# A two-layer graph network: source marks spread by a DMA instead of matrix products, edge projections in two row blocks of the array

## The chip, the cores and the metric

The kernel runs on one core of a Trainium2 chip. That core has a matrix engine (PE, with a separate row for its weight loads, PEld), a vector engine (DVE), a scalar engine (ACT), GpSimd (POOL) and a sync engine (SP), and DMA queues that SP, ACT and POOL issue to. The metric is the device time of one execution in microseconds. A change of 0.2% is 6.2 us here.

## The reference

The graph has 6250 nodes with 64 features and 206,250 directed edges, sorted by destination; edge `e` goes from node `src[e]` to node `dst[e]` and has 16 features for the first layer and 64 for the second. Cut to what matters:

```python
h   = relu(layernorm(x))                                  # layer 0
msg = relu(h[src] + edge_attr_16 @ W_edge.T + b_edge)
agg = segment_sum(msg, dst)
h   = batchnorm((h + agg) @ W1.T + b1)
x   = x + relu(h) @ W2.T + b2
H   = relu(layernorm(x))                                  # layer 1
Y   = relu(concat(H[src], edge_attr_64) @ M_W.T + M_b)
Z   = segment_sum(Y, dst)
out = x + relu(concat(H, Z) @ U_W.T + U_b)
```

Each layer therefore gathers a node's row for every edge, adds the projected edge features, takes relu and sums over the edges of a destination.

## The kernel before

**Tiles and groups.** The edges lie in 1645 tiles of 128, and 47 tiles make a batch. Of each batch 31 tiles go through buckets and 16 are *plain*. A plain tile's node rows are fetched by POOL, one indirect DMA for a tile (L783, `gather_plain`). The edges of a bucket tile are first moved, by another indirect DMA of POOL (L753, `scatter`), to slots of a table in DRAM (`edge_store`), so that a row of that table holds edges whose source lies in a known column of nodes. One row of `edge_store` holds the edge's projection for layer 0, two marks (its source's place in the column, and its destination) and the projection for layer 1. The 34 groups of buckets are read back 128 by 50 at a time. In SBUF the node rows are then picked by matrix products on PE (L1217, `gather`) with a 0/1 matrix that says which edge has which source. This matrix is what the change makes in another way.

**A turn of layer 0.** `dense_turn(m)` runs on PE, ACT and DVE: the bucket group `m+1` in 7 units of 8 columns (the last has 2), called u = 0 to 6, then the plain tiles of batch `m` in two units, v = 0 and 1. For each unit PE gathers, DVE adds the edge part (L1640) and compares destinations with a row of numbers (L1631, a `tensor_tensor` of two operands in SBUF, 128x1024), ACT takes relu (L940), and PE sums the messages by destination (L1229). In the same turn the batch `m+3` is prepared: PE projects its edge features (L1164), ACT moves them to `stage` (L895 and L898), and DVE ranks edges within their columns (L1522 to L1571) and writes the slots where POOL is to scatter them (`slot_idx`, L1571). POOL's iteration `m` is 16 gathers for the plain tiles of batch `m`, then 31 scatters for batch `m+3`. Layer 1 gathers the same edges again; it has no scatters, and its 0/1 matrices are read back from `src_store`, in which layer 0 kept them.

**The order of the work.** Each engine's instructions are written out in order in the code and tied by counting semaphores, with no scheduler. SP's queue issues the loads of edge features (L491), the zeros that a later group's table needs (L541, `edge_store<-zeros`), the loads of a bucket group (L545) and the stores of the 0/1 matrices (L564); before a bucket group is loaded, SP waits until all its scatters have landed (`group_landed`). ACT and SP wait in order, so a DMA stands behind whatever is ahead of it. POOL's gathers are paced by semaphores, so that they don't run ahead of the dense loop.

**The marks before.** For half a unit (4 columns) PE repeats the marks on every partition by four products with the identity (L1199, `spread_marks`) into a bank of `ps_b`. ACT copies them to SBUF (L927, `copy_spread`). DVE compares them with the partition's number (L1616, `match_src`, `tensor_scalar` on 125x512 bf16 values) into one of two slots of `src_match`, and SP stores each unit (L564), 7 stores a group. DVE writes a slot only after its store two units earlier has landed (L1616's wait on `src_stored`).

**The projections before.** `w_both` is 80x128: the 16x64 weights of layer 0 at the upper left and the 64x64 weights of layer 1 at the lower right. One product of 80 rows by 128 columns gives a tile's projections for both layers in one bank of `ps_p`. One activation takes four tiles out of it.

## Time and profile before

| What | us |
| --- | --- |
| Median of 3 runs (range) | 3103.34 (3102.07 to 3105.71) |
| The profiled execution: its own time | 3098.54 |
| Its span from first to last instruction | 3096.7 |
| POOL busy (75% of the span) | 2321.7 |
| PE busy (64%) | 1987.3 |
| DVE busy (49%) | 1524.2 |
| ACT busy (31%) | 958.1 |

The profile is one execution, and engines are busy while an instruction of theirs runs. The busy time of POOL is that of its instructions; the data of an indirect DMA land later. A duration in a row is in microseconds unless it is marked ns, and "<-" behind an idle time names what ended it. "issue" means that nothing in the profile was waited for. L753 is line 753 of the kernel before.

### The profile page before, as it was taken

The page shows a single profiled execution, that of the slowest core. Times are in us where ns is not written, and L with a number is a line of the kernel's source. Part 1 is how long each engine was busy: PE and PEld are TensorE (multiplying, and loading weights), DVE is VectorE, ACT ScalarE, POOL GpSimd, SP SyncE. Part 2 cuts the span into 40 slices and gives each one's busy share as a digit, 9 for nine tenths or more (in the row PEclk, how much of TensorE's full clock was granted, in tenths as well). Part 3 has the DMA queues.
Part 4 walks back from the last instruction along what each step waited for, and adds up shares of the span by engine and source line. Part 5 has one row for each costly group of instructions (what it writes and reads, how often), then busy time and mean ns, then how long its engine had stood idle before and what let it go on. Part 6 is the DMA issues. An engine that isn't in the chain of part 4 may idle for free.

```text
span 3096.7 us, 74535 instructions
## 1 busy us (share of the span) xinstructions
PE 1987.3 (64%) x25733; PEld 1776.7 (57%) x25733; DVE 1524.2 (49%) x2604; ACT 958.1 (31%) x2153; POOL 2321.7 (75%) x2185
## 2 busy tenths in 40 slices
PE   4676765666566766567757665665477767667672
PEld 4566664666555655556656555565456656556562
DVE  6554353445434453344434453345377656666562
ACT  2432332333323332233323333233343222222220
POOL 5777777777777777777777777777357777777774
PEclk9876676767767676676676777677588878878785
DMA  8786667766577666766577665764578878788761
GB/s 274 208 215 201 178 170 184 207 189 181 162 197 211 179 174 172 207 197 185 163 189 213 182 175 163 209 167 126 119 181 210 200 181 200 194 188 199 184 155 45
DMA packets 708077, 567.83 MB, mean 183 GB/s; under 512 B 495468, under 2 KB 609376, under 8 KB 703384
## 3 DMA queue, kind: packets, MB, share of 16 engines
q1 hardware_dynamic: 628632, 403.50, 51.5%
q0 software_dynamic: 69440, 107.94, 12.1%
q10 hardware_dynamic: 9792, 53.18, 4.8%
q8 instruction: 180, 2.95, 0.4%
q14 instruction: 33, 0.27, 0.0%
HBM read 296.23 MB, written 268.18 MB: 182 GB/s over the span
## 4 chain that ended last, share of the span: by engine, by line
POOL 36%; PE 18%; DMA 17%; issue 15%; SPq 5%; DVE 5%; ACT 2%; POOLq 1%; DVEq 0%; ACTq 0%
POOL gathered_rows L783 19%; POOL edge_store L753 18%; DMA src_store<-arena 10%; PE ps_p L1164 6%; PE ps_w L1229 5%; PE ps_r L1217 3%; SPq L564 3%; DMA side<-attr 2%; DMA edge_store<-side,slot_idx 2%; DMA gathered_rows<-node_table_l,plain_slot 2%; PE ps_b L1199 1%; SPq L491 1%; DMA arena<-edge_store 1%; ACT arena L927 1%; DVE arena L1631 1%
## 5 line engine op out<-in xcount | busy, mean ns | idle before, releaser
L783 POOL DMA_INDIRECT gathered_rows<-node_table_l,plain_slot x1116 | 1186.9, 1064 | 355.8 <-issue 321.1
L753 POOL DMA_INDIRECT edge_store<-side,slot_idx x1054 | 1127.1, 1069 | 341.2 <-issue 328.8
L1164 PE MATMUL ps_p<-w_both,side 80*128 80x128 f32 x3228 | 624.2, 361 | 503.4 <-DMA side<-attr 426.4
L1229 PE MATMUL ps_w<-arena 128*64 128x128 f32 (+1 forms) x9040 | 720.0, 315 | 287.0 <-ACT window L935 281.3
L940 ACT ACTIVATE arena<-arena 128x512 f32<-128x512 f32 (+1 forms) x616 | 366.5, 595 | 1657.1 <-PE ps_w L1229 804.6
L1164 PEld LDWEIGHTS ps_p<-w_both,side 80*128 80x128 f32 x3228 | 562.3, 265 | 532.2 <-issue 485.6
L1229 PEld LDWEIGHTS ps_w<-arena 128*64 128x64 f32 x9040 | 569.0, 170 | 352.1 <-ACT window L935 212.3
L1631 DVE TENSOR_TENSOR arena<-par,dst_rel 128x1024 f32<-128x1024 f32 (+1 forms) x476 | 526.2, 1105 | 237.4 <-PE ps_w L1229 234.0
L1616 DVE TENSOR_SCALAR arena<-arena,iota_p 125x512 bf16<-125x512 bf16 (+1 forms) x442 | 163.7, 388 | 805.7 <-DMA src_store<-arena 534.7
L1217 PE MATMUL ps_r<-tab,arena 125*128 125x64 bf16 x5100 | 275.5, 212 | 197.5 <-DVE arena L1616 164.5
L1217 PEld LDWEIGHTS ps_r<-tab,arena 125*128 125x128 bf16 x5100 | 234.3, 111 | 253.2 <-issue 185.6
L1640 DVE TENSOR_TENSOR arena<-ps_r,arena 128x512 f32<-128x512 f32 (+1 forms) x476 | 297.1, 624 | 20.1 <-PE ps_r L1217 17.0
L927 ACT ACTIVATE arena<-ps_b 125x512 bf16<-125x512 f32 (+1 forms) x442 | 239.3, 578 | 52.6 <-PE ps_b L1199 51.9
L1199 PE MATMUL ps_b<-ident_b,marks_b 128*125 128x128 bf16 x1700 | 221.7, 270 | 7.2 <-ACT dst_rel L921 7.2
L895 ACT ACTIVATE side<-ps_p 128x512 f32<-128x512 f32 (+1 forms) x272 | 157.1, 578 | 215.1 <-PE ps_p L1164 214.6
L1199 PEld LDWEIGHTS ps_b<-ident_b,marks_b 128*125 128x125 bf16 x1700 | 175.7, 178 | 7.8 <-issue 6.5
L1654 DVE TENSOR_TENSOR arena<-gathered_rows,side 128x512 f32<-128x512 f32 x70 | 48.4, 691 | 209.5 <-DMA gathered_rows<-node_table_l,plain_slot 200.8
L907 ACT ACTIVATE plain_e<-ps_p 128x512 f32<-128x512 f32 x140 | 82.6, 596 | 120.9 <-PE ps_p L1164 117.1
L1654 DVE TENSOR_TENSOR arena<-gathered_rows,plain_e 128x512 f32<-128x512 f32 x70 | 48.1, 687 | 144.6 <-ACT plain_e L907 118.2
L1217 PE MATMUL ps_r<-tab,ranking 125*128 125x64 bf16 x2550 | 110.0, 205 | 8.8 <-DVE tab L1482 6.8
L1631 DVE TENSOR_TENSOR arena<-par,plain_rel 128x576 f32<-128x576 f32 x140 | 105.5, 753 | 16.6 <-PE ps_w L1229 11.9
L1217 PEld LDWEIGHTS ps_r<-tab,ranking 125*128 125x128 bf16 x2550 | 94.9, 106 | 29.4 <-issue 20.0
(123 smaller groups left out, 1143.3 us busy)
## 6 DMA issues: line engine op xcount, KB each, us to landing
edge_store<-zeros SPq DMA_DIRECT2D x34, 3300.0 KB
arena<-edge_store SPq DMA_DIRECT2D x34, 1650.0 KB
src_store<-arena SPq DMA_DIRECT2D x204, 256.0 KB
side<-attr SPq DMA_DIRECT2D x172, 256.0 KB
arena<-edge_store SPq DMA_DIRECT2D x34, 1056.0 KB
arena<-edge_store SPq DMA_DIRECT2D x34, 594.0 KB
plain_store<-plain_e SPq DMA_DIRECT2D x35, 512.0 KB
side<-plain_store SPq DMA_DIRECT2D x35, 512.0 KB
```

The lines of the kernel that those rows point to most:

```text
L753: pool.indirect_dma_start(out=store, in_=stage[:, c, i, :], in_offset=None, out_offset=bass.IndirectOffsetOnAxis(ap=slot_idx[:, s, t + i:t ...
L783: pool.indirect_dma_start(out=rows[s][:, i, :], out_offset=None, in_=table[layer], in_offset=bass.IndirectOffsetOnAxis(ap=plain_slot[:, s, ...
L895: act.activation(stage[:, c, 0:nt, :].rearrange("p t (l r) -> p t l r", l=2)[:, :, :, 0:D], ps_p[(s + 1 + c) % 2][:, 0:nt * P].rearrange(" ...
L927: act.activation(spread_src[0:NODE_P, (p + i // 2) % 2, i % 2, 0:nt * P], ps_b[(p + i) % 2][0:NODE_P, 0:nt * P], ACT.Copy).then_inc(copied, 1)
L940: act.activation(msg[:, slot, 0:nt, :], pre[:, slot, 0:nt, :], ACT.Relu).then_inc(d.relu_done, 1)
L1164: last = pe.matmul(ps_p[bank][:, i * P:(i + 1) * P], attr_buf[:, slot, e:e + P], w_both[:, :], start=True, stop=True)
L1199: last = pe.matmul(ps_b[(p + i) % 2][0:NODE_P, t * P:(t + 1) * P], marks_b[:, p, j + t:j + t + 1].broadcast_to([P, NODE_P]), ident_b[:, :] ...
L1217: last = pe.matmul(ps_r[slot][:, to:to + D], match, tab[:, j + t, k, :], start=(k == 0), stop=(k == 2))
L1229: mm = pe.matmul(ps_sum[t % 2][:, 0:width], msg[:, slot, t, :], dst_match[:, slot, t, 0:width], start=(first and t <= 1), stop=(last and t ...
L1616: dve.tensor_scalar(src_match[0:NODE_P, slot, i % 2, 0:nt * P], spread_src[0:NODE_P, slot, i % 2, 0:nt * P], iota_p[0:NODE_P, 1:2], None, ...
L1631: dve.tensor_tensor(dst_match[:, slot, 0:nt, 0:width], iota[:, 0:width].unsqueeze(1).broadcast_to([P, nt, width]), rel.unsqueeze(2).broadc ...
L1640: dve.tensor_tensor(pre[:, slot, 0:nt, :], ps_r[(p + u) % 2][:, 0:nt * D].rearrange("p (t d) -> p t d", d=D), edge[p][:, j:j + nt, at:at + ...
```

## The change

**Marks.** The marks of group `m+2` are read at unit 4 of turn `m`. PE turns them by one product with the identity to 50 rows of 128 (`turn_marks`, into partitions 64 to 113 of the bank `ps_c`). ACT copies these rows to SBUF and stores them in DRAM as one row of 6400 numbers (`store_marks`). From there two DMAs on ACT's queue write this row to all 128 partitions: `spread_early` the first 24 columns (128 times 6144 B, 768 KB) behind unit 6, and `spread_late` the other 26 (832 KB) at the start of the next turn. DVE compares in place, a whole unit (1024 values) at a time: 7 comparisons for a group, of which those of units 0 and 1 come behind the plain units and none stands ahead of unit 1. SP stores a group's matrices in two pieces rather than seven. No comparison waits for a store; the spreads wait for those of the group before in the same buffer.

**Projections.** A tile's 16 features of layer 0 now stand on partitions 64 to 79 and its 64 features of layer 1 on 0 to 63. They are projected by two products of 64 columns each, the first into a bank of `ps_b`, the second into `ps_p`; two activations of 256 values a partition replace one of 512.

**POOL's pacing.** The gathers wait for steps of the destination sums (`scattered`) rather than for halves of the mark products. POOL issues as many DMAs as before, in the same order.

The diff, cut to its core (the counts of semaphores that change with it are left out):

```diff
+EARLY_UNITS = 3
+EARLY = EARLY_UNITS * UNIT
+LATE = NODE_COLS - EARLY
...
-PAIR_HALVES = (-1, 0, 1, 1, 2, 2, 3, 4)
+PAIR_STEPS = (-4, -3, -3, -2, -2, -1, -1, 0)
...
+MARKS_READ = 4
+MARKS_TURNED = 10
+MATCHED_AT = {0: 2, 2: 3, 3: 4, 4: 5, 5: 6}
...
+src_early = [cols(arena, at, EARLY * P // 2).bitcast(BF16), src_rest[:, 0:EARLY * P]]
+src_late = src_rest[:, EARLY * P:]
+def src_cols(p, u):
+    j, nt = UNITS[u]
+    return src_early[p][:, j * P:(j + nt) * P] if u < EARLY_UNITS else src_late[:, (j - EARLY) * P:(j - EARLY + nt) * P]
...
-    def store_src(g, p, u):
...
-        sp.wait_ge(src_matched, halves(g, min(2 * u + 1, NH - 1)))
+    def store_src(g, p, k):
+        sp.wait_ge(src_matched, units(g, (EARLY_UNITS, NU)[k] - 1))
...
-        sp.dma_start(src_store[bass.ds(g, 1), :, j * P:(j + nt) * P].rearrange("a p e -> (a p) e"),
-                     src_match[:, slot, :, :].rearrange("p h e -> p (h e)")[:, 0:nt * P]).then_inc(src_stored[slot], 16)
+        sp.dma_start(src_store[bass.ds(g, 1), :, (0, EARLY * P)[k]:(EARLY * P, NODE_COLS * P)[k]].rearrange("a p e -> (a p) e"),
+                     (src_early[p], src_late)[k]).then_inc(src_stored[k], 16)
...
-    for u in range(NU):
-        store_src(0, 0, u)
-        if u in (1, 2):
-            sp.wait_ge(projected, FIRST_LOADS // NQ * len(CHUNKS) + 2 * (u - 2))
-            load_attr(AHEAD, *QUARTERS[u - 1], u - 1)
-        if u == 3:
-            keep_acc(0)
+    store_src(0, 0, 0)
+    for q in range(2):
+        sp.wait_ge(projected, FIRST_LOADS // NQ * len(CHUNKS) + 2 * (q - 1))
+        load_attr(AHEAD, *QUARTERS[q], q)
+    keep_acc(0)
+    store_src(0, 0, 1)
...
-        for u in range(NU):
-            store_src(m + 1, 1 - s, u)
-            if u == 1 and not (isinstance(m, int) and m + 2 >= NB):
-                next_edges(m, s)
-            if more and u in (2, 3, 4, 5):
-                load(m, (2, 3, 4, 5).index(u) + 2)
-            if u == 4:
-                next_plain_idx(0, n, s)
-            if u == 3 and more and more_fill:
-                sp.wait_ge(filled[s], n * 16 + 32)
-                sp.sem_inc(sp_released, 1)
-                fill(m + (AHEAD + 1), s)
+        store_src(m + 1, 1 - s, 0)
+        if not (isinstance(m, int) and m + 2 >= NB):
+            next_edges(m, s)
+        if more:
+            for q in (2, 3):
+                load(m, q)
+        if more and more_fill:
+            sp.wait_ge(filled[s], n * 16 + 32)
+            sp.sem_inc(sp_released, 1)
+            fill(m + (AHEAD + 1), s)
+        if more:
+            load(m, 4)
+        next_plain_idx(0, n, s)
+        if more:
+            load(m, 5)
+        store_src(m + 1, 1 - s, 1)
         for q in range(2):
             load(m + 1, q if not isinstance(m, int) or m + 1 <= LAST_PREPARED else NQ + q)
         store_plain(m)
...
-                    pool.wait_ge(bcast_done, halves(m + 1, PAIR_HALVES[i // 2]))
+                    pool.wait_ge(dense_sems[0].scattered, after_step(m, PAIR_STEPS[i // 2]))
...
+    act.dma_start(w_rows[EDGE_DIM[1]:KD, :], params[0:EDGE_DIM[0], PARAMS["w_edge"]]).then_inc(w_landed, 16)
+    act.dma_start(w_rows[0:EDGE_DIM[1], :], params[0:EDGE_DIM[1], PARAMS["m_edge"]]).then_inc(w_landed, 16)
...
-        act.activation(stage[:, c, 0:nt, :].rearrange("p t (l r) -> p t l r", l=2)[:, :, :, 0:D],
-                       ps_p[(s + 1 + c) % 2][:, 0:nt * P].rearrange("p (t l d) -> p t l d", l=2, d=D),
-                       ACT.Copy).then_inc(evacuated_n, 1)
+        for at, bank in ((0, ps_b), (D + 2, ps_p)):
+            act.activation(stage[:, c, 0:nt, at:at + D], by_tile(bank[(s + 1 + c) % 2][:, 0:nt * D]), ACT.Copy).then_inc(evacuated_n, 1)
...
+        for half, banks in enumerate((ps_b, ps_p)):
+            act.activation(plain_e[:, half, t:t + nt, :], by_tile(banks[bank][:, 0:nt * D]), ACT.Copy).then_inc(plain_staged, 1)
...
-    def copy_spread(g, p, i):
-        nt = HALVES[i][1]
-        act.wait_ge(bcast_done, halves(g, i))
-        act.activation(spread_src[0:NODE_P, (p + i // 2) % 2, i % 2, 0:nt * P], ps_b[(p + i) % 2][0:NODE_P, 0:nt * P],
-                       ACT.Copy).then_inc(copied, 1)
+    def store_marks(g):
+        act.wait_ge(turn_done, g + 1)
+        act.wait_ge(marks_stored, g * 16)
+        act.sem_inc(act_released, 1)
+        act.activation(marks_turned[:, :], marks_ps, ACT.Copy).then_inc(marks_copied, 1)
+        act.wait_ge(marks_copied, g + 1)
+        act.sem_inc(act_released, 1)
+        act.dma_start(mark_rows[bass.ds(g, 1), :].rearrange("a (j e) -> (a j) e", e=P), marks_turned[:, :]).then_inc(marks_stored, 16)
...
+    def spread_early(g, p, used=True):
+        act.wait_ge(marks_stored, g * 16 + 16)
+        act.sem_inc(act_released, 1)
+        if used:
+            act.wait_ge(dense_sems[0].gathered, units(g - 2, EARLY_UNITS - 1))
+            act.sem_inc(act_released, 1)
+            act.wait_ge(src_stored[0], (g - 2) * 16 + 16)
+            act.sem_inc(act_released, 1)
+        act.dma_start(src_early[p], mark_rows[bass.ds(g, 1), 0:EARLY * P].broadcast_to([P, EARLY * P]))\
...
+    def spread_late(g, used=True):
+        if used:
+            act.wait_ge(dense_sems[0].gathered, units(g - 1, NU - 1))
+            act.sem_inc(act_released, 1)
+            act.wait_ge(src_stored[1], (g - 1) * 16 + 16)
+            act.sem_inc(act_released, 1)
+        act.dma_start(src_late, mark_rows[bass.ds(g, 1), EARLY * P:].broadcast_to([P, LATE * P])).then_inc(late_spread, 16)
...
-            if layer == 0:
-                for i in range(2 * u + 2, min(2 * u + 4, NH)):
-                    copy_spread(m + 1, p, i)
+            if layer == 0 and u == 0:
+                spread_late(m + 1)
+            if layer == 0 and u == MARKS_READ and not last:
+                read_meta(0, m + 2, n + 1, s)
+            if layer == 0 and u == MARKS_READ + 1 and not last:
+                store_marks(m + 2)
...
-            if v == 1 and not last:
-                read_meta(layer, m + 2, n + 1, s)
+            if layer == 1 and v == 1 and not last:
+                read_meta(1, m + 2, n + 1, s)
+            if layer == 0 and v == 0 and not last:
+                spread_early(m + 2, s)
...
-            if layer == 0 and v == 1 and not last:
-                for i in range(2):
-                    copy_spread(m + 2, s, i)
...
-            last = pe.matmul(ps_p[bank][:, i * P:(i + 1) * P], attr_buf[:, slot, e:e + P],
-                             w_both[:, :], start=True, stop=True)
+            pe.matmul(ps_b[bank][:, i * D:(i + 1) * D], attr_buf[EDGE_DIM[1]:KD, slot, e:e + P],
+                      w_rows[EDGE_DIM[1]:KD, :], start=True, stop=True)
+            last = pe.matmul(ps_p[bank][:, i * D:(i + 1) * D], attr_buf[0:EDGE_DIM[1], slot, e:e + P],
+                             w_rows[0:EDGE_DIM[1], :], start=True, stop=True)
...
-    def spread_marks(g, p, i):
-        d, (j, nt) = dense_sems[0], HALVES[i]
-        if i == 0:
-            pe.wait_ge(d.meta_done, g * 2 + 2)
-        pe.wait_ge(copied, halves(g, i))
-        for t in range(nt):
-            last = pe.matmul(ps_b[(p + i) % 2][0:NODE_P, t * P:(t + 1) * P],
-                             marks_b[:, p, j + t:j + t + 1].broadcast_to([P, NODE_P]), ident_b[:, :],
-                             start=True, stop=True)
-        last.then_inc(bcast_done, 1)
+    def turn_marks(g, p):
+        pe.wait_ge(dense_sems[0].meta_done, g * 2 + 2)
+        if not (isinstance(g, int) and g == 0):
+            pe.wait_ge(marks_copied, g)
+        pe.matmul(marks_ps, marks_b[:, p, :], ident_b[:, :], start=True, stop=True).then_inc(turn_done, 1)
...
-        if layer == 0:
...
-    def match_src(g, gn, p, i):
...
-        dve.wait_ge(copied, halves(g, i) + 2)
-        if i % 2 == 0 and not (isinstance(gn, int) and src_stores(gn, p, u) == 0):
-            dve.wait_ge(src_stored[slot], src_stores(gn, p, u) * 16)
-        dve.tensor_scalar(src_match[0:NODE_P, slot, i % 2, 0:nt * P], spread_src[0:NODE_P, slot, i % 2, 0:nt * P],
+    def match_src(g, gn, p, u):
+        if u == 0:
+            dve.wait_ge(early_spread[p], gn * 16 + 16)
+        if u == EARLY_UNITS:
+            dve.wait_ge(late_spread, g * 16 + 16)
+        dve.tensor_scalar(src_cols(p, u)[0:NODE_P, :], src_cols(p, u)[0:NODE_P, :],
                           iota_p[0:NODE_P, 1:2], None, ALU.is_equal).then_inc(src_matched, 1)
...
-            if layer == 0:
-                for i in range(2 * u + 2, min(2 * u + 4, NH)):
-                    match_src(g, gn, p, i)
+            if layer == 0 and u in MATCHED_AT:
+                match_src(g, gn, p, MATCHED_AT[u])
             if more and u == 0:
                 match_columns(m + AHEAD, 1 - s)
             bucket_step(layer, g, p, u, at + u, (par + u) % 2)
...
-            if layer == 0 and v == 1 and not last:
-                for i in range(2):
-                    match_src(m + 2, n + 1, s, i)
             plain_step(layer, n, s, v, at + (NU + v), (par + NU + v) % 2)
+        if layer == 0 and not last:
+            for u in range(2):
+                match_src(m + 2, n + 1, s, u)
```

The first place is SP's queue around the first group of layer 0, the rows after the two loads of bucket groups. Before:

```order
L545 DMA arena<-edge_store 128x50x66 x2
L564 DMA src_store<-arena 128x1024 x2
L491 DMA side<-attr 16x1024
L491 DMA side<-attr 64x1024
L564 DMA src_store<-arena 128x1024
L491 DMA side<-attr 16x1024
L491 DMA side<-attr 64x1024
L564 DMA src_store<-arena 128x1024
L581 DMA acc_kept_l<-acc 64x6250
L564 DMA src_store<-arena 128x1024 x2
L564 DMA src_store<-arena 128x256
```

In the changed kernel the same place reads (line numbers are its own; L573 is the store of the matrices):

```order
L556 DMA arena<-edge_store 128x50x66 x2
L573 DMA src_store<-arena 128x3072
L502 DMA side<-attr 16x1024
L502 DMA side<-attr 64x1024
L502 DMA side<-attr 16x1024
L502 DMA side<-attr 64x1024
L590 DMA acc_kept_l<-acc 64x6250
L573 DMA src_store<-src_rest 128x3328
```

Seven stores have become two, one ahead of the loads of edge features and one behind them all.

The second place is DVE in the first turn of layer 0, from the ranking within columns (L1545, L1552) to the first step behind unit 1 (L1557). Before:

```order
L1545 TENSOR_TENSOR ranking<-col_copies,col_loc 128x16
L1552 TENSOR_REDUCE ranking<-equal 128x16
L1552 TENSOR_REDUCE ranking<-equal 128x2x8
L1552 TENSOR_REDUCE ranking<-equal 128x4x4
L1552 TENSOR_REDUCE ranking<-equal 128x8x2
L1616 TENSOR_SCALAR arena<-arena,iota_p 125x512 x2
L1640 TENSOR_TENSOR arena<-ps_r,arena 128x512
L1631 TENSOR_TENSOR arena<-par,dst_rel 128x1024
L1557 TENSOR_TENSOR ranking<-ps_p,ranking 128x31x50
```

In the changed kernel:

```order
L1575 TENSOR_TENSOR ranking<-col_copies,col_loc 128x16
L1582 TENSOR_REDUCE ranking<-equal 128x16
L1582 TENSOR_REDUCE ranking<-equal 128x2x8
L1582 TENSOR_REDUCE ranking<-equal 128x4x4
L1582 TENSOR_REDUCE ranking<-equal 128x8x2
L1669 TENSOR_TENSOR arena<-ps_r,arena 128x512
L1660 TENSOR_TENSOR arena<-par,dst_rel 128x1024
L1587 TENSOR_TENSOR ranking<-ps_p,ranking 128x31x50
```

The two comparisons of marks (L1616) between the ranking and unit 1 are gone, so that L1640 of unit 1 (now L1669) stands right behind the ranking.

The third place is ACT at the end of that turn, from the last chunk's edge features to the relu of the first plain unit and the marks of the next group. Before:

```order
L895 ACTIVATE side<-ps_p 128x6x64
L898 ACTIVATE side<-marks 128x3x2
L927 ACTIVATE arena<-ps_b 125x256
L940 ACTIVATE arena<-arena 128x512
L940 ACTIVATE arena<-arena 128x128
L907 ACTIVATE plain_e<-ps_p 128x4x2x64 x2
L940 ACTIVATE arena<-arena 128x512
L920 ACTIVATE marks_b<-arena 128x50
L921 ACTIVATE dst_rel<-arena,minus_base 128x50
L907 ACTIVATE plain_e<-ps_p 128x4x2x64 x2
L927 ACTIVATE arena<-ps_b 125x512 x2
L940 ACTIVATE arena<-arena 128x512
```

In the changed kernel (L938 and L941 are `store_marks`, L952 is `spread_early`):

```order
L907 ACTIVATE side<-ps_b 128x3x64
L907 ACTIVATE side<-ps_p 128x3x64
L908 ACTIVATE side<-marks 128x3x2
L938 ACTIVATE marks_turned<-ps_c 50x128
L941 DMA mark_rows<-marks_turned 50x128
L974 ACTIVATE arena<-arena 128x512
L974 ACTIVATE arena<-arena 128x128
L952 DMA arena<-mark_rows 128x3072
L918 ACTIVATE plain_e<-ps_b 128x256
L918 ACTIVATE plain_e<-ps_p 128x256
L918 ACTIVATE plain_e<-ps_b 128x256
L918 ACTIVATE plain_e<-ps_p 128x256
```

The copies of spread marks are gone, reading the marks has moved ahead of these rows, and two DMAs stand in ACT's queue, with the waits that they bring; an activation of 512 values has become two of 256.

## Rows read from the trace of the kernel before

The rows stand in groups, in the order in which the prediction comes to them.

**Rows 1.** Windows: length; busy us PE, PEld, DVE, ACT, POOL; clock; DMA share.

```profile
22.10:2203.00 2180.90, 1409.72 (x15701) 1273.13 (x15699) 959.49 (x1774) 705.12 (x1643) 1688.86 (x1612) 0.71 0.67 186
2203.00:2270.40 67.40, 33.97 (x168) 26.99 (x169) 36.34 (x74) 30.26 (x42) 6.65 (x7) 0.59 0.43 95
2270.40:3066.70 796.30, 523.80 (x9730) 457.50 (x9728) 506.78 (x700) 219.50 (x462) 625.09 (x558) 0.80 0.78 185
```

**Rows 2.** Waits of POOL: waited for, total, times, longest.

```profile
POOL edge_store L753 <- issue: 328.8, 1013, 20.5
POOL gathered_rows L783 <- issue: 321.1, 1053, 0.3
```

**Rows 3.** Timeline, DVE, turn 9: start, length, operation.

```profile
704.75 1.76 DVE L1525 TENSOR_TENSOR ranking<-par,col_loc 128x1550 bf16<-128x1550 f32 x1
706.43 0.68 DVE L1640 TENSOR_TENSOR arena<-ps_r,arena 128x512 f32<-128x512 f32 x1
707.03 1.22 DVE L1631 TENSOR_TENSOR arena<-par,dst_rel 128x1024 f32<-128x1024 f32 x1
...
709.15 0.83 DVE L1552 TENSOR_REDUCE ranking<-equal 128x16 f32<-128x256 bf16 x4
709.90 0.79 DVE L1616 TENSOR_SCALAR arena<-arena,iota_p 125x512 bf16<-125x512 bf16 x2
710.61 0.68 DVE L1640 TENSOR_TENSOR arena<-ps_r,arena 128x512 f32<-128x512 f32 x1
711.21 1.21 DVE L1631 TENSOR_TENSOR arena<-par,dst_rel 128x1024 f32<-128x1024 f32 x1
```

**Rows 4.** Timeline, POOL, the same stretch.

```profile
704.93 2.41 POOL L753 DMA_INDIRECT edge_store<-side,slot_idx  x1 [0.30 <-issue]
707.64 1.43 POOL L753 DMA_INDIRECT edge_store<-side,slot_idx  x1 [0.30 <-issue]
709.38 0.96 POOL L753 DMA_INDIRECT edge_store<-side,slot_idx  x1 [0.30 <-issue]
710.64 0.96 POOL L753 DMA_INDIRECT edge_store<-side,slot_idx  x1 [0.30 <-issue]
711.91 1.34 POOL L753 DMA_INDIRECT edge_store<-side,slot_idx  x1 [0.30 <-issue]
```

**Rows 5.** Timeline, PE products, the same stretch.

```profile
707.89 0.42 PE L1199 MATMUL ps_b<-ident_b,marks_b 128*125 128x128 bf16 x4
708.14 1.11 PE L1164 MATMUL ps_p<-w_both,side 80*128 80x128 f32 x8
709.18 0.72 PE L1229 MATMUL ps_w<-arena 128*64 128x72 f32 x16
```

**Rows 6.** Timeline, PE weight loads, the same stretch.

```profile
708.09 0.97 PEld L1164 LDWEIGHTS ps_p<-w_both,side 80*128 80x128 f32 x8
```

**Rows 7.** Timeline, POOL, start-up: its first indirect DMA.

```profile
22.16 1.13 POOL L753 DMA_INDIRECT edge_store<-side,slot_idx  x1 [20.48 <-issue]
```

**Rows 8.** Timeline, DVE, line 1571 (slots), turn 0.

```profile
165.13 0.28 DVE L1571 SCALAR_TENSOR_TENSOR slot_idx<-slot_f,first_row,col_loc 128x31 int32<-128x31 f32 x1 [0.88 <-issue]
```

**Rows 9.** Timeline, DVE, line 1571, turn 8.

```profile
655.51 0.25 DVE L1571 SCALAR_TENSOR_TENSOR slot_idx<-slot_f,first_row,col_loc 128x31 int32<-128x31 f32 x1 [1.24 <-DMA edge_store<-side,slot_idx]
```

**Rows 10.** Timeline, POOL, first scatter of iteration 0.

```profile
168.94 1.00 POOL L753 DMA_INDIRECT edge_store<-side,slot_idx  x1 [0.30 <-issue]
```

**Rows 11.** Timeline, POOL, first scatter of iteration 8.

```profile
678.61 1.00 POOL L753 DMA_INDIRECT edge_store<-side,slot_idx  x1 [0.30 <-issue]
```

**Rows 12.** Chain that ended last, start-up and first group: start, length.

```profile
39.43 12.81 DMA edge_store<-zeros
...
120.93 6.24 DMA src_store<-arena
...
134.10 9.11 DMA src_store<-arena
```

**Rows 13.** Costliest groups: the comparison with the partition number.

```profile
L1616 DVE TENSOR_SCALAR arena<-arena,iota_p 125x512 bf16<-125x512 bf16 (+1 forms) x442 | 163.7, 388 | 805.7 <-DMA src_store<-arena 534.7
```

113 lines of the change are left out of this document (51 added, 62 removed).

## The prediction

> **What bounds the kernel now.** I read the windows first, then POOL's waits, then one stretch of a turn on three engines. The windows part the span into start-up, layer 0, the passage between the layers and layer 1 [rows 1]. The reader is to see that in layer 0 POOL is busy for 1688.86 of 2180.90 us with 1612 indirect DMAs, and DVE, PE and ACT far less of the time. POOL's idle time there is no slack: without the one wait of 20.5 us at the start it is (308.3 + 321.1) / (1012 + 1053) = 0.305 us an instruction, and never ended by another engine [rows 2]. So 1688.86 + 1611 x 0.305 = 2180.2 us is all of the window but 0.7 us. POOL goes from one indirect DMA to the next without a gap that anyone else makes. What the change takes from PE, ACT and DVE is therefore worth nothing by itself. The time moves only if a POOL instruction gets longer or shorter, if POOL begins later, or if POOL comes to wait. Layer 1 and the passage between the layers [rows 1] keep their instructions, so I leave both as they are.
>
> **How long POOL's instructions take.** An undisturbed one takes 0.96 us [rows 4]. 1612 of them would be 1547.5 us, so 141.3 us of layer 0 is stretch, 4.2 us for each of 34 groups. The rows show where it comes from [rows 3, 4]. The instruction that starts at 704.93 starts while L1525 runs (704.75 to 706.51) and ends at 707.34, 0.83 us behind L1525's end. The next starts at 707.64, inside L1631 (707.03 to 708.25), and ends at 709.07, 0.82 us behind its end. The one at 710.64 starts while L1616 runs (709.90 to 710.69) and takes 0.96. The one at 711.91 starts inside L1631 (711.21 to 712.42) and ends at 713.25, 0.83 us behind its end. So a DVE operation of two SBUF operands (L1525, L1631) holds up a POOL instruction that starts while it runs, until 0.83 us after its end; L1616, one SBUF operand, does not. With a period of 0.96 + 0.30 = 1.26 us and L1631's 1.22 us, a start at a random phase costs on average (1.22 - 0.13) squared / 2 / 1.26 = 0.47 us for each such operation.
>
> The Trainium skill, "SBUF — State Buffer", section "Who interferes with whom", says that tensor_scalar in its two-port modes takes the port pair shared with GpSimd for its whole length and blocks it, and infers that a tensor_tensor doesn't hold up descriptor generation. The rows show the opposite of both, 0.96 us beside L1616 and 2.41 and 1.43 beside L1525 and L1631 [rows 3, 4].
>
> **The change, part by part.** The sum starts from the profiled execution, 3098.54 us, which is 4.80 below the median of 3103.34.
>
> *Marks, on PE, ACT and DVE.* Per group, thirteen sets of products (0.42 us for four, [rows 5]), their copies and their comparisons go; a product, a copy, three DMAs and seven comparisons of twice the width come. POOL hides all of it, so I cost it at nothing. That cover holds as long as POOL's slots are written in time: in a steady turn the slots are ready at 655.51 + 0.25 and POOL wants them at 678.61 [rows 9, 11], 22.9 us of slack a turn.
>
> *New waits.* DVE's first comparison of a group waits for `spread_early`, and that of unit 3 for `spread_late`. Behind them on DVE stand the edge additions, L1631 and the slots; PE's gathers wait for those comparisons, and POOL for the slots. The spreads wait in ACT's queue for the last gather of their buffer and for the store of the matrices, with plain evacuations and relus behind them. No broadcast of this kind is in the trace. Bounds for each: nothing, if it lies beside the other loads, or the 12.81 us of the 3300 KB of zeros, the largest transfer [rows 12]; they carry 768 and 832 KB. A quarter of 12.81 is 3.2, the value I take. Even both at 12.81 exceed the slack by only 25.6 - 22.9 = 2.7 us. The seven stores waited for before (DVE waits 534.7 us for them [rows 13], inside the same slack) become two that only spreads wait for. So this costs nothing in steady turns; the upper end stays in the rivals.
>
> *Projections.* Eight matmul records (four tiles) take 1.11 us, their weight loads 0.97 us [rows 5, 6]. Twice as many products of half the columns take between half (0.55 us, if the two row blocks run beside each other) and 1.94 us (twice the loads). That is -0.6 to +0.8 us for four tiles. I take +0.3, inside the slack, and nothing for the sum. At start-up it isn't covered: POOL's first DMA at 22.16 [rows 7] stands behind the first four tiles and their evacuation, now two activations. Bounds -0.6 to +0.8 from the products and 0 to +0.6 for the second activation; I take +0.2 us in all.
>
> *First group.* Before turn 0 the marks of group 0 go out and come back before DVE can start, two transfers in a row that were not there. The waits for stores in the chain, 6.24 and 9.11 us [rows 12], go. The two new transfers lie between nothing and 2 x 12.81. So the slots of turn 0 come between 15.4 us earlier and 10.3 later. They are ready at 165.41, and POOL wants them at 168.94 [rows 8, 10], a slack of 3.5. The cost is 0 to 6.8 us; with the two transfers near the 6.24 us of the store, 12.5 in all, nothing is late. I take 0.5.
>
> *Phase of DVE against POOL.* This is the term that counts. Comparisons that do not disturb POOL go from between the ones that do, so each L1631 meets POOL's instructions at another phase. In unit 1 this can be worked out. L1525 fixes POOL's phase: after it the starts are 707.64, 709.38 and 710.64 whatever came before. The pair of L1616 at 709.90 goes, so L1640 of unit 1 starts about 0.71 us earlier, at 709.90, and L1631 at 710.50. That is 0.14 us ahead of POOL's start at 710.64, which then ends 0.83 behind L1631's end (711.71), at 712.54, a stretch of 0.94 in place of 0.38 now. If L1631 starts a little behind 710.64 instead, POOL's instruction slips through and the next misses it too: 0 in place of 0.38. L1631 also waits for the destination sums of two steps before (L1229, 709.18 to 709.90 [rows 5]), and ahead of these stand the projections, whose price is open by -0.6 to +0.8, and a set of mark products of 0.42 that goes. A margin of 0.14 us is too thin to call, so for the forecast I put unit 1 at the random-phase value, 0.47: 31 turns that prepare a batch x (0.47 - 0.38) = +2.8 us. For the rest, six L1631 at 0.47 and L1525 at 1.0 (a first start 0 to 1.26 us into its 1.76 us leaves 1.13 on average, less 0.13) make 3.8 of the 4.2 us a turn, so they lie near the random value already, and I take no change for them.
>
> *Sum.* 3098.54 + 0.2 + 0.5 + 2.8 = 3102.0, and with the 4.80 to the median 3106.8, say 3107.
>
> **Rivals.**
> *Unit 1 falls ahead of POOL (slower).* L1631 of unit 1 starts before POOL does in every turn, as the 0.14 us say. 31 x (0.94 - 0.38) = +17.4 in place of +2.8: 3121. For it: the row arithmetic. Against it: any delay of L1631 over 0.14 us, by PE's doubled loads above all. It decides from L1631 starting before POOL.
> *Unit 1 slips behind.* The stretch of 0.38 goes: -11.8 in place of +2.8, 3092. For it: the loads, if they cost +0.8.
> *The dense loop outgrows its slack.* Both spreads take 12.81 us and nothing hides: The 2.7 us over the slack come back in each of 31 turns, 84 us: 3191. Against it: they carry a quarter of the bytes, and DMA's share is 0.67 [rows 1].
> *Comparisons hold POOL up after all.* Were the stretch due to L1616 and not to L1631, time in it would matter. There are 34 x 7 = 238 comparisons of twice the width for 442. If they take as long a value, nothing goes; if they take no longer each, 204 x 0.388 = 79 us of the 163.7 go [rows 13]. Half of that, 40 us, is 3067. Against it: POOL's 0.96 at 710.64 [rows 4]. The rule of the Trainium skill named above ("SBUF — State Buffer") speaks for it.
> *That the change does nothing* to POOL's phase is part of the forecast.
>
> **How the numbers follow.** Chances: the forecast .45, unit 1 ahead .30, unit 1 behind .15, the loop outgrown .06, the comparisons .04. The forecast's own range is 3095 to 3116: 0 to 6.8 for the first group, -0.6 to +1.4 for the start, and a drift of a quarter microsecond a turn in the other units' phases, 8 us, either way. For the 8 in 10 it reaches from unit 1 behind to unit 1 ahead with some of the first group's bound: 3091 to 3127. A measurement of this kernel tells 0.2%, 6.2 us, from no change, so faster means below 3097.1 and slower above 3109.5. Of the forecast's .45, .27 lie between, .13 above and .05 below. Of unit 1 ahead, .25 lie above and .05 between; of unit 1 behind, .12 below and .03 between. Faster .05 + .12 + .04 = .21, within .27 + .05 + .03 = .35, slower .13 + .25 + .06 = .44.
>
> **What would show it.** POOL's waits should still be "issue" alone, 0.305 us each, in layer 0; a wait for DVE's slots there would mean that the loop outgrew its slack. The window's POOL time less 0.96 us for each instruction gives the stretch: 141 us stays, goes up by 17, or down by 12, and the timeline of one turn shows on which side of POOL's start L1631 of unit 1 lies. The rows of the new comparisons should show POOL at 0.96 beside them. POOL's first DMA should come at 22.1 to 22.8, and the slots of turn 0 before 169. I am wrong in kind if the time moves and neither POOL's durations nor its gaps account for it.

## The result: 23% slower, and the profile after

| | before | changed |
| --- | --- | --- |
| Median of 10 runs, us (range) | 3102.70 (3088.1 to 3106.07) | 3814.22 (3799.48 to 3850.59) |
| Ratio to before, 95% interval | | 1.2323 (1.2279 to 1.2368) |
| Span of the profiled execution, us | 3096.7 | 3819.0 |

The forecast was 3107 (3091 to 3127); the change costs 712 us. The first part of the profile's page has each engine's busy time, share of the span and instructions:

```profile
PE 3311.9 (87%) x27295; PEld 2744.1 (72%) x27295; DVE 1472.5 (39%) x2400; ACT 778.2 (20%) x2157; POOL 2327.0 (61%) x2185
```

PE was busy for 1987.3 us and POOL for 2321.7. PE has gone from 64 to 87% of a longer span, while POOL's work is the same. The windows of the changed kernel answer to [rows 1], one each for layer 0, the passage and layer 1 (length; busy PE, PEld, DVE, ACT, POOL; clock; DMA share):

```profile
24.70:2888.10 2863.40, 2696.25 (x17091) 2210.51 (x17091) 903.23 (x1562) 518.58 (x1627) 1693.15 (x1612) 0.56 0.57 161
2888.10:2989.60 101.50, 70.56 (x336) 56.66 (x336) 40.54 (x82) 36.78 (x61) 6.66 (x7) 0.56 0.33 84
2989.60:3787.00 797.40, 522.27 (x9730) 456.15 (x9729) 507.14 (x700) 219.60 (x462) 626.14 (x558) 0.80 0.77 184
```

Layer 0 is 682.5 us longer, and the passage 34.1. Layer 1, in which nothing changed, takes 1.1 us more. In layer 0 POOL is busy for 1693.15 us with the same 1612 instructions, 4.3 more than before: the extra time is idle time of POOL, 1170.3 us against 492.0. PE is busy for 2696 of 2863 us, against 1410 of 2181 before, at a granted clock of 0.56 (0.71 before). So PE's busy time there has grown by 1286.5 us: 604.0 went into what had been its idle time (771.2 us, now 167.2), and 682.5 are what layer 0 is longer. POOL's waits answer to [rows 2]:

```profile
POOL edge_store L765 <- PE ps_w L1266: 520.9, 135, 13.1
...
POOL gathered_rows L795 <- PE ps_w L1266: 113.4, 57, 6.4
...
POOL gathered_rows L795 <- DVE arena L1683: 40.0, 18, 18.1
```

POOL now waits for PE's destination sums, which pace it: the bound has moved from POOL to PE. What fills PE is the new projections, in the groups by shape:

```profile
L1205 PE MATMUL ps_p<-w_rows,side 64*128 64x64 f32 x3228 | 1060.0, 428 | 0.0
L1203 PE MATMUL ps_b<-w_rows,side 16*128 16x64 f32 x3228 | 1051.5, 424 | 67.1 <-DVE ranking L1587 61.0 <-DMA side<-attr 5.4 <-ACT acc L897 0.7
```

Added up they are 2111.5 us, or 1908 if the overlap of neighbouring products is counted once, against 624 for the one product of before. One run of them in a turn, first at full clock (2.4 GHz) and, 9 us later, at half (1.2 GHz), answers to [rows 5]:

```profile
1203.48 0.43 PE L1203 MATMUL ps_b<-w_rows,side 16*128 16x64 f32 x2
1203.85 0.43 PE L1205 MATMUL ps_p<-w_rows,side 64*128 64x64 f32 x2
1204.21 0.43 PE L1203 MATMUL ps_b<-w_rows,side 16*128 16x64 f32 x2
...
1212.08 0.68 PE L1203 MATMUL ps_b<-w_rows,side 16*128 16x64 f32 x2
1212.69 0.69 PE L1205 MATMUL ps_p<-w_rows,side 64*128 64x64 f32 x2
1213.31 0.68 PE L1203 MATMUL ps_b<-w_rows,side 16*128 16x64 f32 x2
```

Each product (two records) starts 0.36 us after the one before at full clock, and 0.61 at half. Eight products, four tiles, take 2.9 and 4.9 us. Before it was 1.11 at full clock [rows 5], and at half clock, in the same turn of the kernel before:

```profile
716.31 2.02 PE L1164 MATMUL ps_p<-w_both,side 80*128 80x128 f32 x8
```

So the price of four tiles has gone up by 1.8 and by 2.9 us. At start-up, too, POOL's first instruction is late, by 2.6 us against [rows 7]:

```profile
24.74 1.13 POOL L765 DMA_INDIRECT edge_store<-side,slot_idx  x1 [23.14 <-issue]
```

### The profile page after: what moved, and what is told of

Its sections match the earlier page's. It is cut to its first block and busy times, and to the rows that moved or that the text cites. A ratio compares the mean times of both kernels' runs of the same rounds, so it can differ in the third digit from the quotient of the medians.

```text
span 3819.0 us, 76124 instructions
## 1 busy us (share of the span) xinstructions
PE 3311.9 (87%) x27295; PEld 2744.1 (72%) x27295; DVE 1472.5 (39%) x2400; ACT 778.2 (20%) x2157; POOL 2327.0 (61%) x2185
## 5 line engine op out<-in xcount | busy, mean ns | idle before, releaser
L1203 PE MATMUL ps_b<-w_rows,side 16*128 16x64 f32 x3228 | 1051.5, 424 | 67.1 <-DVE ranking L1587 61.0
L1205 PE MATMUL ps_p<-w_rows,side 64*128 64x64 f32 x3228 | 1060.0, 428 | 0.0
L1266 PE MATMUL ps_w<-arena 128*64 128x128 f32 (+1 forms) x9040 | 810.4, 343 | 271.3 <-ACT window L969 265.2
L1203 PEld LDWEIGHTS ps_b<-w_rows,side 16*128 16x128 f32 x3228 | 758.5, 290 | 256.4 <-issue 87.1
L1205 PEld LDWEIGHTS ps_p<-w_rows,side 64*128 64x128 f32 x3228 | 766.3, 293 | 180.7
L1660 DVE TENSOR_TENSOR arena<-par,dst_rel 128x1024 f32<-128x1024 f32 (+1 forms) x476 | 527.9, 1109 | 750.9 <-PE ps_w L1266 748.0
L1669 DVE TENSOR_TENSOR arena<-ps_r,arena 128x512 f32<-128x512 f32 (+1 forms) x476 | 298.7, 628 | 499.3 <-PE ps_r L1254 494.5
L1254 PE MATMUL ps_r<-tab,src_rest 125*128 125x64 bf16 x3876 | 252.3, 236 | 45.0 <-DVE src_rest L1645 44.9
L1254 PEld LDWEIGHTS ps_r<-tab,src_rest 125*128 125x128 bf16 x3876 | 204.8, 125 | 110.2 <-DVE src_rest L1645 53.6
L907 ACT ACTIVATE side<-ps_b 128x256 f32<-128x256 f32 (+1 forms) x272 | 100.5, 369 | 686.6 <-PE ps_p L1205 686.6
L1660 DVE TENSOR_TENSOR arena<-par,plain_rel 128x576 f32<-128x576 f32 x140 | 106.6, 761 | 18.9 <-PE ps_w L1266 14.2
L1254 PE MATMUL ps_r<-tab,arena 125*128 125x64 bf16 x1224 | 75.0, 234 | 38.6 <-DVE arena L1645 37.8
L1254 PE MATMUL ps_r<-tab,side 125*128 125x64 bf16 x2550 | 107.3, 203 | 0.0
## 6 DMA issues: line engine op xcount, KB each, us to landing
arena<-edge_store SPq DMA_DIRECT2D x34, 1650.0 KB, 15.4
```

Of the source, the lines that this page charges most:

```text
L907: act.activation(stage[:, c, 0:nt, at:at + D], by_tile(bank[(s + 1 + c) % 2][:, 0:nt * D]), ACT.Copy).then_inc(evacuated_n, 1)
L1203: pe.matmul(ps_b[bank][:, i * D:(i + 1) * D], attr_buf[EDGE_DIM[1]:KD, slot, e:e + P], w_rows[EDGE_DIM[1]:KD, :], start=True, stop=True)
L1205: last = pe.matmul(ps_p[bank][:, i * D:(i + 1) * D], attr_buf[0:EDGE_DIM[1], slot, e:e + P], w_rows[0:EDGE_DIM[1], :], start=True, stop=True)
L1254: last = pe.matmul(ps_r[slot][:, to:to + D], match, tab[:, j + t, k, :], start=(k == 0), stop=(k == 2))
L1266: mm = pe.matmul(ps_sum[t % 2][:, 0:width], msg[:, slot, t, :], dst_match[:, slot, t, 0:width], start=(first and t <= 1), stop=(last and t ...
L1660: dve.tensor_tensor(dst_match[:, slot, 0:nt, 0:width], iota[:, 0:width].unsqueeze(1).broadcast_to([P, nt, width]), rel.unsqueeze(2).broadc ...
```

## The experiments

The theories: the row blocks cost the time, by their number, their banks, their place or their height (A); or the spreads do, by waits that outgrow the slack (B). For the phase term there was theory S, that operations with two operands in SBUF stretch POOL. The edits are cut to what matters, and a time without a range is that of one execution.

**The marks alone.**

```diff
-    pe.matmul(ps_b[bank][...], attr_buf[EDGE_DIM[1]:KD, ...], w_rows[EDGE_DIM[1]:KD, :])
-    pe.matmul(ps_p[bank][...], attr_buf[0:EDGE_DIM[1], ...], w_rows[0:EDGE_DIM[1], :])
+    pe.matmul(ps_p[bank][...], attr_buf[:, ...], w_both[:, :])
```

> Marks as in the change, projections as before (one product of 80 rows and 128 columns, one activation). Theory A (the projections in two row blocks cost the time): four tiles take 1.1 us on PE at full clock again, POOL has no gaps in layer 0, and the time is 3085 to 3130. Theory B (the spreads by DMA cost it, by waits that outgrow the slack): POOL keeps waiting for other engines, and the time stays above 3600.

3118.61 us (3113.96 to 3121.70) beside 3106.57 for before; ratio 1.0040 (1.0026 to 1.0054). Layer 0 of this kernel, as a window:

```profile
22.10:2212.30 2190.20, 1237.61 (x14034) 1104.01 (x14033) 904.58 (x1573) 497.66 (x1235) 1699.20 (x1612) 0.69 0.74 211
```

The 23% are in the projections, and theory B falls. 0.4% stays with the marks. In layer 0 POOL has no gaps but its 0.305 us (491.0 for 1611), and its instructions take 1699.2 us where they took 1688.9, 10.3 more. That compares one profiled execution with one, and they are 15.4 us apart; in layer 1, which the change leaves alone, POOL's instructions take 3.5 us more too (628.6 against 625.1). So stretch is most of what the marks cost, but its size is uncertain by several us.

**The row blocks alone**, with both products in the bank of before.

```diff
-    pe.matmul(ps_p[bank][:, i * P:(i + 1) * P], attr_buf[:, ...], w_both[:, :])
+    pe.matmul(ps_p[bank][:, i * P:i * P + D], attr_buf[EDGE_DIM[1]:KD, ...], w_rows[EDGE_DIM[1]:KD, :])
+    pe.matmul(ps_p[bank][:, i * P + D:(i + 1) * P], attr_buf[0:EDGE_DIM[1], ...], w_rows[0:EDGE_DIM[1], :])
```

> Marks as before, projections in the two row blocks (64 to 79 and 0 to 63), but both into the one bank of before, with one activation of 512. Theory A1 (going from one row block of the array to another costs, whatever the bank): a tile takes 0.36 us at full clock and 0.61 at half, time 3600 to 3900. Theory A2 (going from one PSUM bank to another costs): a tile takes 0.22 us, time near 3100. Theory B (the marks cost it): near 3100 with a tile at any price.

3936.70 us, a little above A1's range. A product starts 0.61 us after the one before at half clock and 0.36 at full, as in the changed kernel (the expectation has these prices for "a tile", but they are those of a product). So the row blocks cost the time without the spreads, and without a change of bank.

**Grouped**: four products of 16 rows, then four of 64.

```diff
-    for i in range(nt): (16-row product; 64-row product)
+    for i in range(nt): 16-row product
+    for i in range(nt): 64-row product
```

> The changed kernel, with the four 16-row products of a chunk in a row and then the four 64-row ones, so that the row block and the bank change once in four products and not at each. Theory A1 or A2 (the going back and forth costs): within a run of four the weight loads follow each other at 0.11 us again, four tiles take 1.8 us or less at full clock in place of 2.9, time 3100 to 3400. Theory A3 (a product in a block of fewer than 128 rows costs by itself, or each weight load of another product does): four tiles stay at 2.9 us and the time at 3700 to 3850.

3359.27 us, between the two. The same products in the timeline of PE, four to a row:

```profile
1225.62 1.10 PE L1204 MATMUL ps_b<-w_rows,side 16*128 16x64 f32 x8
1226.65 1.10 PE L1204 MATMUL ps_p<-w_rows,side 64*128 64x64 f32 x8
```

Four products take 1.03 us in place of 4 x 0.36 = 1.44. Three of four changes are gone, 0.41 us, so a change costs 0.14 us, and a product among its like takes 0.22. PE is still 94% busy (a row further down), and POOL still waits.

**All rows**: both products over 80 rows.

```diff
-    attr_buf[EDGE_DIM[1]:KD, ...], w_rows[EDGE_DIM[1]:KD, :]    and    attr_buf[0:EDGE_DIM[1], ...], w_rows[0:EDGE_DIM[1], :]
+    attr_buf[:, ...], w_rows[:, 0:D]    and    attr_buf[:, ...], w_rows[:, D:2 * D]
```

> The changed kernel, with both products of a tile over all 80 rows (the other block's weights are zero), still 64 columns each, still into two banks. Theory A1 (change of row block): the weight loads run ahead again, 16 records of four tiles at 0.11 us are 1.8 us or less, time 3100 to 3400. Theory A2 (change of bank) or A3' (twice the products, whatever their rows): 2.9 us for four tiles, time 3700 to 3850.

3114.68 us: as many products and weight loads, into the same two banks, and the cost is gone. In its timeline a product starts 0.43 us after the one before, at half clock:

```profile
1204.44 0.63 PE L1205 MATMUL ps_p<-w_rows,side 80*128 80x64 f32 x2
1204.86 0.64 PE L1203 MATMUL ps_b<-w_rows,side 80*128 80x64 f32 x2
1205.29 0.64 PE L1205 MATMUL ps_p<-w_rows,side 80*128 80x64 f32 x2
```

So neither the number of products nor the change of bank is it.

**The same start**: the 16-row product on partitions 0 to 15.

```diff
-    attr_buf[EDGE_DIM[1]:KD, ...], w_rows[EDGE_DIM[1]:KD, :]
+    attr_buf[0:EDGE_DIM[0], ...], w_rows[0:EDGE_DIM[0], :]
```

> The changed kernel, but the 16-row product starts at partition 0 like the 64-row one: layer 0's projection takes the first 16 features of layer 1 and their weights, so its values are not the reference's. Row counts still go 16, 64, 16, 64, in two banks. Theory A1a (another start of the row block costs): products follow at 0.22 us at full clock as over all 80 rows, PE falls under 90% busy and the time is 3100 to 3130. Theory A1b (another number of rows costs): 0.36 us a product, 3700 to 3850.

3842.01 us, with 0.36 us a product at full clock and 0.61 at half: A1a falls. What is left is the height.

**The same height of 16 rows**, at two places.

```diff
-    attr_buf[0:EDGE_DIM[1], ...], w_rows[0:EDGE_DIM[1], :]
+    attr_buf[0:EDGE_DIM[0], ...], w_rows[0:EDGE_DIM[0], :]
```

> The changed kernel, with both products 16 rows high, the first on partitions 64 to 79, the second on 0 to 15; layer 1's projection leaves out 48 of its 64 features. Theory A1b (a change of the number of rows between one product and the next costs, the place does not): 0.22 us a product at full clock, 3100 to 3130. Theory A1c (any change of the row block costs, in place or in height): 0.36 us a product, 3750 to 3850.

3110.07 us: the height it is. The timeline shows more than was expected:

```profile
1000.07 0.42 PE L1203 MATMUL ps_b<-w_rows,side 16*128 16x64 f32 x1
1000.07 0.42 PE L1205 MATMUL ps_p<-w_rows,side 16*128 16x64 f32 x1
1000.28 0.42 PE L1203 MATMUL ps_b<-w_rows,side 16*128 16x64 f32 x1
1000.29 0.42 PE L1205 MATMUL ps_p<-w_rows,side 16*128 16x64 f32 x1
```

The two products of a tile start 0.01 us or less apart and run side by side. At half clock a pair of records follows the one before after 0.21 us, so that four tiles, eight pairs, take about as long as the eight records of before (2.02).

**80 rows and 64.**

```diff
-    attr_buf[EDGE_DIM[1]:KD, ...], w_rows[EDGE_DIM[1]:KD, :]
+    attr_buf[:, ...], w_rows[:, 0:D]
```

> The changed kernel, with layer 0's product over all 80 rows (the other block's weights are zero) and layer 1's over rows 0 to 63: heights go 80, 64, 80, 64, both from row 0. If every change of the height costs: 0.36 us a product at full clock, 3750 to 3850. If only a 16-row product costs, or blocks that leave the other's rows free: 0.22 us a product, 3100 to 3130.

3694.22 us, a little under the range, with 0.36 us a product at full clock as expected:

```profile
1002.44 0.43 PE L1205 MATMUL ps_p<-w_rows,side 64*128 64x64 f32 x2
1002.80 0.43 PE L1203 MATMUL ps_b<-w_rows,side 80*128 80x64 f32 x2
1003.17 0.43 PE L1205 MATMUL ps_p<-w_rows,side 64*128 64x64 f32 x2
```

So a change from 80 rows to 64 costs like one from 16 to 64, and it isn't 16 rows as such.

**A lighter gather.**

```diff
-    for k in range(3):
+    for k in range(3 if layer else 1):
```

> The changed kernel, with one of the three gather products (L1254) of each column in layer 0; the middle and low parts of the node rows are left out. Theory P (PE itself is the bound of a turn): 13 sets of 12 products, 0.76 us each at half clock, lose two thirds, 6.6 us of a turn of 85.2, and the time falls by 32 x 6.6 = 210 us to about 3600, more if the granted clock rises. Rival (PE is busy but a wait elsewhere sets the turn, such as a spread or the slots): less than 60 us less, 3750 or more.

3748.16 us, 66 less than the changed kernel's median, whose runs spread from 3799 to 3851: theory P missed, and the rival too, by a few us. The working was wrong in part, since four products take 0.39 us at half clock and not a third of what twelve take (rows of the changed kernel and of this one):

```profile
1208.13 0.82 PE L1254 MATMUL ps_r<-tab,src_rest 125*128 125x64 bf16 x12
```

```profile
1017.49 0.39 PE L1255 MATMUL ps_r<-tab,src_rest 125*128 125x64 bf16 x4
```

That is 13 x 0.43 = 5.6 us a turn, 179 in 32 turns. Of these, 66 came. Over one stretch of 2100 us the changed kernel and this one read:

```profile
300.00:2400.00 2100.00, 1997.16 (x12622) 1641.96 (x12622) 637.66 (x1099) 366.17 (x1171) 1228.08 (x1164) 0.53 0.57 161
```

```profile
300.00:2400.00 2100.00, 1964.90 (x10373) 1588.49 (x10372) 647.44 (x1116) 376.82 (x1205) 1231.15 (x1201) 0.52 0.59 165
```

PE's idle time goes from 103 to 135 us. Over all of layer 0 PE's busy time falls by 112 us, not 179 (2583.8 in place of 2696.3); the projections take 33 us more than in the changed kernel, at a granted clock of 0.54 in place of 0.56. Its idle time grows by 41 us, 32 of them in two waits for DVE's ranking (73.4 in place of 61.0, and 22.4 in place of 3.0). So PE is not the only bound of a turn: where it is relieved, it waits for DVE instead. How much of a turn each of them sets, one run so near both expectations does not tell.

**The change mended**: both products 64 rows high, on partitions 0 to 63 and 64 to 127, the latter with 48 rows of zeros.

```diff
-    attr_buf[EDGE_DIM[1]:KD, ...], w_rows[EDGE_DIM[1]:KD, :]
+    attr_buf[EDGE_DIM[1]:P, ...], w_rows[EDGE_DIM[1]:P, :]
+    dve.memset(side[EDGE_DIM[1]:P, 0:attr_cols], 0.0)    (once, ahead of the loads)
```

> The changed kernel, with layer 0's product taken over 64 rows (partitions 64 to 127, of which 48 hold zeros) like layer 1's over 0 to 63, each still into its own bank. Theory H (only a change of height makes one product wait for the other): the two products of a tile start together, as in the run with 16 and 16 rows, four tiles take 1.7 us at half clock against 4.9, PE is busy for less than 70% of layer 0, POOL has no gaps, and the time is 3100 to 3130, what the marks alone took. Rival (blocks of 64 rows follow one another): 3.4 us for four tiles at half clock as over all 80 rows, PE near 87% busy, time 3110 to 3140. If a tile stays at 1.23 us at half clock, theory H falls, with 3700 or more.

3115.27 us (3105.41 to 3120.00) beside 3099.65; ratio 1.0050 (1.0033 to 1.0067), about what the marks alone cost (1.0040). PE is busy for 59% of a stretch of layer 0 (1126.5 of 1900 us), and POOL has no gap over 0.31 us there. The products run side by side (timeline of PE, at full clock):

```profile
1000.07 0.27 PE L1205 MATMUL ps_b<-w_rows,side 64*128 64x64 f32 x1
1000.08 0.27 PE L1207 MATMUL ps_p<-w_rows,side 64*128 64x64 f32 x1
1000.19 0.27 PE L1205 MATMUL ps_b<-w_rows,side 64*128 64x64 f32 x1
1000.19 0.27 PE L1207 MATMUL ps_p<-w_rows,side 64*128 64x64 f32 x1
```

Eight pairs, 0.11 us apart, take about the 1.11 us that four products of 80 rows took for four tiles. The kernel wins nothing by it, since POOL hides PE.

**The row of numbers in PSUM.** With the marks spread by DMA and the projections of before, a bank of `ps_b` is free.

```diff
+    pe.matmul(iota_ps, prm("identity"), iota)          # iota_ps is in ps_b[1]; once for each layer
-    dve.tensor_tensor(dst_match[...], iota[...], rel..., ALU.is_equal)
+    dve.tensor_tensor(dst_match[...], iota_ps[...], rel..., ALU.is_equal)    # and col_match (L1555) likewise
```

> Marks as in the change, projections as before (its time was 3118.6), and the row of numbers that L1660 and L1555 compare with copied once to the free bank of ps_b, so that these operations have one operand in PSUM and one in SBUF. Theory S (an operation of two SBUF operands stretches POOL's instruction that starts while it runs): of the stretch 106 us (L1660, layer 0), 94 (layer 1) and 30 (L1555) go, 3118.6 - 230 = 2889, or up to 2960 if POOL then waits for others at places. Rival (the stretch comes from DVE's work at large, or the copy makes these operations longer): 3080 to 3160.

2904.10 us (2899.28 to 2905.59) beside 3104.08: ratio 0.9349 (0.9331 to 0.9367). This beats both kernels. DVE's operation takes as long as before (1220 ns), and a POOL instruction that starts while it runs takes 0.94 us:

```profile
L1664 DVE TENSOR_TENSOR arena<-ps_b,dst_rel 128x1024 f32<-128x1024 f32 x408 | 497.8, 1220 | 742.5 <-PE ps_w L1267 736.5 <-issue 4.0
```

```profile
711.28 1.23 DVE L1664 TENSOR_TENSOR arena<-ps_b,dst_rel 128x1024 f32<-128x1024 f32 x1 [23.36 <-PE ps_w L1267]
```

```profile
711.85 0.94 POOL L796 DMA_INDIRECT gathered_rows<-node_table_l,plain_slot  x1 [0.30 <-issue]
```

POOL's instructions are shorter in both layers:

```profile
22.10:2092.30 2070.20, 1255.06 (x14035) 1121.08 (x14033) 904.17 (x1570) 496.53 (x1235) 1574.67 (x1612) 0.70 0.79 223
...
2158.90:2871.30 712.40, 530.09 (x9730) 462.92 (x9730) 505.23 (x699) 218.59 (x461) 537.66 (x558) 0.83 0.87 206
```

Layer 0 has 1574.7 us of POOL in place of 1699.2, layer 1 537.7 in place of 625 before (0.96 an instruction). Theory S holds for these operations, and with it the prediction's account of what bounds the kernel before.

## Why the prediction was wrong

**What bounds the kernel before: right.** POOL does, and most of its stretch comes from DVE's operations of two SBUF operands: moving one operand of two such operations to PSUM took 6.5% off the time. ("Never ended by another engine" is not quite what POOL's waits say: they lay some 100 of its gaps to PE, ACT or DVE. Each of these is 0.3 us like the others, so the sum stands.) The page "SBUF — State Buffer" of the Trainium skill, section "Who interferes with whom", infers that such a tensor_tensor leaves descriptor generation alone; the run shows the opposite.

**That the comparisons with the partition number leave POOL alone: wrong.** The prediction read it from the 0.96 us of the instruction at 710.64 [rows 4]. That one starts 0.05 us before L1616's end at 710.69 [rows 3]; held up until 0.83 us behind that end, it would take 0.88 us, less than the 0.96 that it takes undisturbed, so it can't tell. The changed kernel can, where a comparison takes 0.47 us. Three in a row on DVE, and POOL beside the second:

```profile
1198.24 1.27 DVE L1645 TENSOR_SCALAR src_rest<-src_rest,iota_p 125x1024 bf16<-125x1024 bf16 x3
```

```profile
1198.78 1.15 POOL L795 DMA_INDIRECT gathered_rows<-node_table_l,plain_slot  x1 [0.30 <-issue]
```

The second comparison ends at 1199.11, and POOL 0.82 us behind it. Of the 33 POOL instructions of this kernel that start at least 0.16 us before the end of a comparison of 1024 values, 31 end 0.83 us behind it, give or take 0.06. So the rule on tensor_scalar that the prediction quotes from the Trainium skill ("SBUF — State Buffer", "Who interferes with whom") agrees with the trace, and what the rival "comparisons hold POOL up after all" supposed is true of a small part of the stretch: in layer 0, 1.4 us of it lay beside L1616 before, and 3.7 lie beside L1645 with the marks alone. That the error cost the forecast so little was luck.

**The projections: the step that failed.** The prediction put twice as many products of half the columns between 0.55 and 1.94 us for four tiles at full clock, "-0.6 to +0.8", took +0.3 and called it inside the slack. It measured 2.9 us, +1.8, beyond the upper end. The bounds knew only two ways, side by side or one after the other at the rate of the weight loads. They left out a third: that a change of height between products holds the next one back. That costs 0.14 us a product at full clock (grouped, against 0.22 for a product among its like) and 0.613 - 0.427 = 0.19 at half (the changed kernel against all rows). Products of one height stayed inside the bounds: 8 x 0.22 = 1.8 us one after the other, and 1.11 side by side, so that the lower end of 0.55 was too low as well. The prediction did not weigh the rule that bears on this: the Trainium skill, "TensorEngine Tiling (Array Packing)", "Key Properties", says that changing the tiling mode, not just the tile, drains TensorE, and that different tiles run in parallel. The runs agree: 16 beside 16 and 64 beside 64 rows run together, while 16 and 64, or 80 and 64, in turn wait. No run tried other pairs of heights.

**The sum over a turn: left out.** The slack was taken for a turn (22.9 us), the price for four tiles. With 47 tiles a turn, +0.8 would have been 9.4 us, still inside. The measured +1.8 is 21 at full clock, as good as all of the slack. And the clock did not stay: 0.71 in layer 0 before, 0.56 after, 0.53 in the stretch above, where PE was 95% busy. At half clock it is 47 x 2.9 / 4 = 34 us, more than the slack. Like stretches of layer 0 had a granted clock of 0.68 with the marks alone (PE 56% busy), 0.63 with all rows (87%) and 0.55 grouped (94%):

```profile
300.00:2200.00 1900.00, 1072.41 (x12461) 959.34 (x12457) 760.72 (x1323) 420.44 (x1048) 1473.03 (x1402) 0.68 0.73 208
```

```profile
300.00:2200.00 1900.00, 1660.48 (x15312) 1555.71 (x15311) 761.06 (x1328) 444.62 (x1411) 1469.01 (x1414) 0.63 0.75 209
```

```profile
300.00:2300.00 2000.00, 1876.17 (x14393) 1699.49 (x14393) 729.16 (x1262) 416.17 (x1331) 1391.09 (x1334) 0.55 0.68 192
```

With 16 rows in both blocks PE was 65% busy, as before [rows 1], and the clock was 0.59, lower than the 0.71 there:

```profile
300.00:2200.00 1900.00, 1239.88 (x15261) 1107.48 (x15260) 761.61 (x1323) 442.03 (x1406) 1472.56 (x1402) 0.59 0.74 208
```

What sets the granted clock is not shown. How much of the 712 us is the clock, and how much the wait between products at a given clock, no run parts.

**The cover of "costs nothing": named, and its end mis-sized.** PE's share of 65% in layer 0 could grow to the 87% of the kernel with all rows without costing more than the marks; with the products grouped, at 94%, layer 0 was longer (2409 us) and POOL waited 232.0 us for PE's destination sums. The rival "the dense loop outgrows its slack", at .06, came true in kind, but by PE and not by the spreads, and at 712 us, not 84.

**The new waits of the marks: right.** With the marks alone no gap of POOL in layer 0 is over 0.31 us, and the two stores and the spreads cost nothing that shows.

**The first group: right.** With the marks alone the slots of turn 0 are ready at 166.2 and POOL wants them at 171.9, so nothing is late (0.5 us was taken). In the changed kernel they come at 203.0, and POOL waits 15.3 us for them.

**The phase term: right in kind.** The marks alone add 12 us, between the forecast's +2.8 and the rival's +17.4. Unit 1 could not be called, as the prediction said. It also differs from turn to turn, which the prediction missed: L1525 does not fix POOL's phase in every turn. Before, L1631 of unit 1 starts 0.70 us ahead of POOL, as in [rows 3, 4], in 14 of the 31 turns, and anywhere in the others; the stretch there is 0.46 us on average, not 0.38. With the marks alone it is 0.53: about 0.95 in 11 turns, where L1660 starts 0.11 to 0.18 us ahead of POOL, and next to nothing in 9, where POOL slips through. One of these:

```profile
708.10 0.68 DVE L1669 TENSOR_TENSOR arena<-ps_r,arena 128x512 f32<-128x512 f32 x1
708.89 1.23 DVE L1660 TENSOR_TENSOR arena<-par,dst_rel 128x1024 f32<-128x1024 f32 x1
```

```profile
708.85 0.95 POOL L765 DMA_INDIRECT edge_store<-side,slot_idx  x1 [0.31 <-issue]
710.11 0.96 POOL L765 DMA_INDIRECT edge_store<-side,slot_idx  x1 [0.30 <-issue]
```

L1660 starts 0.04 us behind POOL, which slips through at 0.95. So unit 1 adds 2.0 us in 31 turns, near the +2.8 by luck, and the other bucket units take as much away. The 10.3 us come from elsewhere. If each POOL instruction is laid to the DVE operation that runs when it starts, about 6.9 come from the destination comparisons of the plain units, which the sum left out, 3.3 from L1525 (now L1555) and 2.2 from the comparisons of marks, while the undisturbed instructions take 2.0 less.

**The start: mis-sized.** +0.2 us expected, +2.6 measured (24.74 against 22.16). From PE's first projection to POOL's first instruction it is 3.97 us before, 6.93 in the changed kernel, 5.64 with all rows and 3.94 mended. So of the 2.96 us 1.7 come from products that follow one another in place of running together, and 1.3 from the change of height; the second activation costs nothing, since the mended kernel has it too. The products there follow each other at 0.61 us in the changed kernel and at 0.43 with all rows, as they do at half clock in the turns; the bounds had been read at full clock.
